# Loads of context and tokens first, bank copies on two engines in two attentions, and a new issue order in a fused four-layer attention kernel

### What is the reference?

```python
# L0: queries from x; keys and values from ctx and x (256 keys); 16 heads of 16
attn = softmax(where(mask, q @ k.T / 16, -inf)); h = attn @ v @ out_w + out_b + x
x = gelu(rmsnorm(h) @ mlp_w1 + mlp_b1) @ mlp_w2 + mlp_b2 + x
# L1: 32 query heads on 8 key heads of 8, keys and values from ctx (128 keys)
x = layernorm(softmax(q @ k.T / sqrt(8) + mask) @ v @ Wo + bo + x) * gamma + beta
# L2: token shift, five low-rank mixes, a state recurrence over the tokens, channel mix
s_new = k_l * v_l + w_l * s;  y_l = r_l @ (faaaa * k_l * v_l + s)
x = x + (groupnorm(y) * silu(g)) @ Wo.T;  x = x + sigmoid(xr @ fWr.T) * (relu(xk @ fWk.T)**2 @ fWv.T)
# L3: 16 heads of 16, keys and values from layernorm(ctx) (128 keys)
x = x + tanh(gate) * (softmax(q @ k.T / 4) @ v) @ Wo.T
```

### What does the change do?

The context and tokens of the first pair are issued ahead of the weights, which are split by query, key and value, and each first use waits for its own piece. The biases are split in the same way, so that the two rows for the values come first; the gate and the other rows come later. TensorE's first step waits for the identity alone, and constants that are used late are made later on VectorE; the matrix that spreads the values has two planes in place of eight, with the same products. In the first pair's layer 0 attention and in the last attention of the last pair, the bank copies alternate between ScalarE (even jobs) and VectorE (odd jobs). The waits for free score and output banks are worked out from the order of the stages. All four engines' orders are rewritten over the whole kernel; the extracts show the beginning and the end.

```diff
 
 PE_ORDER = """
-@start xT cT q0 k0l k0c v0c v0l k1 v1 @first scores0.0 aT turn0.0 scores0.4 turn0.1 turn0.2 turn0.3 weigh0.1 scores0.8
-weigh0.3 turn0.4 cT turn0.5 turn0.6 turn0.7 scores0.12 weigh0.5 turn0.8 turn0.9 weigh0.7 weigh0.9 turn0.10 turn0.11
-turn0.12 weigh0.11 turn0.13 turn0.14 turn0.15 weigh0.13 sum0 weigh0.15 o0 nT u0 u1 u2 u3 m2 x1T q1 scores1.0 xT q0 k0l
...
-xcT fr fk fv x4T q3 @end scores3.0 turn3.0 scores3.4 turn3.1 turn3.2 weigh3.1 turn3.3 turn3.4 weigh3.3 turn3.5 turn3.6
-weigh3.5 turn3.7 weigh3.7 sum3 o3
...
+@start xT cT q0 k0l k0c v0c k1 v0l @first aT @start v1 @first scores0.0 turn0.0 turn0.1 scores0.4 turn0.2 weigh0.1
+turn0.3 scores0.8 weigh0.3 cT turn0.4 turn0.5 turn0.6 turn0.7 scores0.12 weigh0.5 turn0.8 weigh0.7 turn0.9 turn0.10
+weigh0.9 turn0.11 turn0.12 turn0.13 weigh0.11 turn0.14 turn0.15 weigh0.13 sum0 weigh0.15 o0 nT u0 u1 u2 u3 m2 x1T q1
+scores1.0 xT q0 k0l turn1.0 scores1.4 turn1.1 k0c weigh1.0 turn1.2 turn1.3 weigh1.1 v0c weigh1.2 turn1.4 scores1.8
...
+@end scores3.0 turn3.0 scores3.4 turn3.1 turn3.2 turn3.3 weigh3.1 turn3.4 weigh3.3 turn3.5 turn3.6 turn3.7 weigh3.5
+weigh3.7 sum3 o3
...
 ACT_ORDER = """
-@start xT k0l k0c k1 @first aT exps0.0 exps0.1 turn0.0 exps0.2 exps0.3 turn0.1 turn0.2 turn0.3 exps0.4 exps0.5 exps0.6
-turn0.4 exps0.7 exps0.8 turn0.5 turn0.6 exps0.9 turn0.7 turn0.8 turn0.9 exps0.10 exps0.11 turn0.10 exps0.12 turn0.11
...
-turn3.6 xaT turn3.7 sum3 t d1 k2 d2 decay r2 g2 yT yn ynT xcT fr fk x4T q3 @end exps3.0 exps3.1 turn3.0 exps3.2
...
+@start xT k0l k0c k1 @first aT exps0.0 exps0.1 exps0.2 exps0.3 turn0.0 turn0.2 exps0.4 exps0.5 exps0.6 exps0.7 turn0.4
+turn0.6 exps0.8 exps0.9 exps0.10 turn0.8 exps0.11 exps0.12 exps0.13 turn0.10 exps0.14 exps0.15 turn0.12 turn0.14 sum0
+hn apply0 u0 u1 u2 u3 x1T xT exps1.0 exps1.1 k0l exps1.2 exps1.3 k0c exps1.4 exps1.5 exps1.6 exps1.7 exps1.8 exps1.9
...
+x4T q3 @end exps3.0 exps3.1 turn3.0 exps3.2 exps3.3 turn3.2 exps3.4 exps3.5 exps3.6 exps3.7 turn3.4 turn3.6 sum3
...
-vr1 bonus g2 vr2 vr3 vr4 vr5 vr6 vr7 yT yn y2 o2 norm4 apply4 shift0 fv @end mask3.0 mask3.1 mask3.2 mask3.3 mask3.4
-mask3.5 mask3.6 mask3.7 inv3 sum3 o3
...
+vr2 vr3 vr4 vr5 vr6 vr7 bonus g2 yT yn y2 o2 norm4 apply4 shift0 fv @end mask3.0 mask3.1 mask3.2 mask3.3 turn3.1
+mask3.4 mask3.5 mask3.6 mask3.7 turn3.3 turn3.5 inv3 turn3.7 sum3 o3
...
@@ -309,13 +307,24 @@
 EMPTIES.update({("turn", layer, n): {0: "A", 1: "D", 3: "A"}[layer] for layer in NJ for n in range(NJ[layer])})
+TURNED = {("first", 0): "AD", ("end", 3): "AD"}
+
+
+def emptier(phase, name):
+
+    engines = TURNED.get((phase, name[1])) if name[0] == "turn" else None
+    return engines[name[2] % len(engines)] if engines else EMPTIES[name]
+
+
 PRODUCTS = [s for s in ORDER["PE"] if s[2] in EMPTIES]
 MADE = {s: n for n, s in enumerate(PRODUCTS)}
 LEFT = {s: n for e, name in (("A", "ACT"), ("D", "DVE"))
-        for n, s in enumerate(s for s in ORDER[name] if EMPTIES.get(s[2]) == e)}
+        for n, s in enumerate(s for s in ORDER[name] if s[2] in EMPTIES and emptier(s[0], s[2]) == e)}
 assert len(LEFT) == len(MADE) == len(PRODUCTS)
-IN_ORDER = {"start": [], "first": [0, 1], "second": [0, 1], "steady": [0, 3, 1], "closing": [0, 3, 1], "last": [3], "end": [3]}
+STAGES = {"start": [], "first": [0, 1], "second": [0, "r", 1], "steady": [0, 3, "r", 1],
+          "closing": [0, 3, "r", 1], "last": [3, "r"], "end": [3]}
+IN_ORDER = {p: [stage for stage in STAGES[p] if stage != "r"] for p in PHASES}
...
@@ -384,6 +393,17 @@
     return earlier, TIMES["steady"] - 1 if earlier == "steady" else None
 
 
+def stage_before(phase, i, stage):
+
+    k = STAGES[phase].index(stage)
+    while k == 0:
+        if phase == "first":
+            return None
+        phase, i = phase_before(phase, i)
+        k = len(STAGES[phase])
+    return phase, i, STAGES[phase][k - 1]
+
@@ -574,12 +596,6 @@
 
         @block.sync
         def _(sp):
-            sp.dma_start(W0t[:, 0:qkv], wl0[:, 0:qkv]).then_inc(s_w, 16)
-            sp.dma_start(colt[:, :, :], cols).then_inc(s_w, 16)
-            sp.dma_start(rowt[:, :, :], rows.partition_broadcast(P)).then_inc(s_w, 16)
-            sp.dma_start(gate_t[:, 0:1], gate.partition_broadcast(P)).then_inc(s_w, 16)
-
@@ -620,7 +636,16 @@
                         sp.dma_start(tile[to:to + 16, at:at + CT * C], w[of:of + 16, at:at + CT * C]).then_inc(signal, 16)
 
             program("start", None)
+            sp.dma_start(W0t[:, 0:CT * C], wl0[:, 0:CT * C]).then_inc(s_wq, 16)
+            sp.dma_start(W0t[:, CT * C:2 * CT * C], wl0[:, CT * C:2 * CT * C]).then_inc(s_wk, 16)
+            sp.dma_start(colt[:, :, :], cols).then_inc(s_w, 16)
+            sp.dma_start(W0t[:, 2 * CT * C:qkv], wl0[:, 2 * CT * C:qkv]).then_inc(s_wv, 16)
+            for n in (ROWS.index("v0_b"), ROWS.index("v1_b")):
+                sp.dma_start(rowt[:, n:n + 1, :], rows[:, n:n + 1, :].partition_broadcast(P)).then_inc(s_row, 16)
             sp.dma_start(W1t[:, :], wl1).then_inc(s_w1, 16)
+            sp.dma_start(gate_t[:, 0:1], gate.partition_broadcast(P)).then_inc(s_gate, 16)
+            sp.wait_ge(s_wv, 16)
+            sp.dma_start(rowt[:, 1:len(ROWS) - 1, :], rows[:, 1:len(ROWS) - 1, :].partition_broadcast(P)).then_inc(s_rows, 16)
...
@@ -648,8 +673,7 @@
 
         @block.tensor
         def _(pe):
-            pe.wait_ge(s_setup_d, 4)
-            pe.wait_ge(s_w, WEIGHTS_IN)
+            pe.wait_ge(s_const, 2)
...
@@ -690,6 +714,24 @@
+                def score_banks_free(stage):
+
+                    last = stage_before(phase, i, stage)
+                    if last is not None:
+                        p, k, done = last
+                        if done == "r":
+                            pe.wait_ge(sems["kv"], counts(p, k)[0]("kv"))
+                        else:
+                            pe.wait_ge(sems["masked"], counts(p, k)[0]("masked", FIRST[p][done] + NJ[done]))
+
+                def output_bank_free(stage):
+
+                    last = stage_before(phase, i, stage)
+                    if last is not None:
+                        p, k, done = last
+                        name = "y" if done == "r" else f"attn{done}"
+                        pe.wait_ge(sems[name], counts(p, k)[0](name))
...
-                    if layer == 1 and n == 0 and phase != "first":
-                        pe.wait_ge(sems["kv"], turn("kv"))
-                    elif phase == "end" and n == 0:
-                        pe.wait_ge(sems["kv"], before("kv"))
-                    elif g >= QUAD:
+                    if n == 0:
+                        score_banks_free(layer)
+                    else:
                         pe.wait_ge(sems["masked"], turn("masked", g))
-                    elif phase != "first":
-                        pe.wait_ge(sems["masked"], before("masked"))
...
@@ -734,24 +772,14 @@
-                    if layer == 0 and n == 1 and phase != "first":
-                        pe.wait_ge(sems["attn1"], before("attn1"))
-                    if layer == 3 and n == 1:
-                        if phase == "last":
-                            pe.wait_ge(sems["attn1"], before("attn1"))
-                        elif phase == "end":
-                            pe.wait_ge(sems["y"], before("y"))
-                        else:
-                            pe.wait_ge(sems["attn0"], turn("attn0"))
-                    if layer == 1 and n == 0:
-                        if phase == "first":
-                            pe.wait_ge(sems["attn0"], turn("attn0"))
-                        else:
-                            pe.wait_ge(sems["y"], turn("y"))
+                    if n == (0 if layer == 1 else 1):
+                        output_bank_free(layer)
                     if layer != 1 and n % 2 == 0:
                         return
-                    turned = ("turn", layer, n)
-                    pe.wait_ge(leaves(turned), left(turned))
+                    for m in (n,) if layer == 1 else (n - 1, n):
+                        turned = ("turn", layer, m)
+                        if m == n or emptier(phase, turned) != emptier(phase, ("turn", layer, n)):
+                            pe.wait_ge(leaves(turned, phase), left(turned))
...
@@ -830,15 +855,25 @@
                         transposes("cT", CX)
                     elif step == "q0":
                         pe.wait_ge(leaves("xT"), left("xT"))
+                        if phase == "start":
+                            pe.wait_ge(s_wq, 16)
                         channel_major("q0", W0["q"], xT)
                     elif step == "k0c":
                         pe.wait_ge(leaves("cT"), left("cT"))
+                        if phase == "start":
+                            pe.wait_ge(s_wk, 16)
                         channel_major("k0c", W0["k"], cT)
...
@@ -979,9 +1015,8 @@
 
         @block.scalar
         def _(act):
-            act.wait_ge(s_w, WEIGHTS_IN)
             act.wait_ge(s_const, 3)
```

(79 more changed lines are left out.)

377 lines of the change are left out of this document (189 added, 188 removed).

### What does the profiler show before the change?

How to read it: one execution, slowest core, us unless ns; L and a number is a source line. 1 busy time by engine, 2 the same in 40 slices (tenths; PEclk the granted TensorE clock), 3 DMA queues, 4 the chain that set the end, 5 groups by cost and what they waited for, 6 DMA issues and landing times.

```text
span 1126.1 us, 23973 instructions
## 1 busy us (share of the span) xinstructions
PE 980.3 (87%) x7776; PEld 699.8 (62%) x7776; DVE 806.4 (72%) x3113; ACT 739.1 (66%) x2675; POOL 256.7 (23%) x349
## 2 busy tenths in 40 slices
PE   5779898998999899998999899998999899888356
PEld 4456566765766577665767577665766577556144
DVE  3408758886878776977878777987878776966623
ACT  1828853887658973788658983887658973881116
POOL 3102304031320413032321413031311413120300
PEclk9889999999999999999999999999999999989576
DMA  9100000000010000000010001000010000000000
GB/s 303 41 1 17 6 1 24 2 8 2 2 33 8 2 2 20 16 8 1 2 33 8 2 2 28 7 8 2 1 33 8 2 2 10 2 3 10 0 1 10
DMA packets 18091, 18.90 MB, mean 17 GB/s; under 512 B 7216, under 2 KB 16432, under 8 KB 17712
## 3 DMA queue, kind: packets, MB, share of 16 engines
q1 hardware_dynamic: 17968, 17.37, 5.1%
HBM read 15.27 MB, written 2.10 MB: 15 GB/s over the span
## 4 chain that ended last, share of the span: by engine, by line
PE 60%; DVE 14%; ACT 10%; issue 6%; POOL 2%; POOLq 0%; DVEq 0%; ACTq 0%
PE ring L678 16%; PE ring L688 15%; PE ring L730 9%; PE psS L719 5%; ACT E L1029 5%; DVE S L1213 3%; PE psO L764 2%; PE psO L772 2%; PE ring L897 2%; PE ring L669 2%; PE psO L805 2%; PE ring L887 1%; DVE slot L1389 1%; PE psS L788 1%; DVE SS L1432 1%
## 5 line engine op out<-in xcount | busy, mean ns | idle before, releaser
L1029 ACT ACTIVATE E<-S,nmax 128x128 f32<-128x128 f32 (+1 forms) x1024 | 423.7, 419 | 32.4 <-PE ring L730 21.3
L1213 DVE CUSTOM_DVE_ANT_0 S<-psS,mb 128x128 f32<-128x128 f32 (+1 forms) x1024 | 263.0, 319 | 39.8 <-ACT E L1029 17.2
L678 PE MATMUL ring<-slot,w_l 128*128 128x256 f32 x992 | 243.9, 393 | 16.5 <-ACT slot L990 12.3
L730 PE MATMUL ring<-ident,E 128*128 128x128 f32 x1280 | 202.3, 289 | 29.5 <-ACT E L1029 25.3
L678 PEld LDWEIGHTS ring<-slot,w_l 128*128 128x128 f32 x992 | 185.5, 195 | 54.8 <-ACT slot L990 14.6
L730 PEld LDWEIGHTS ring<-ident,E 128*128 128x128 f32 x1280 | 144.9, 145 | 101.8 <-ACT E L1029 63.0
L1029 ACT ACTIVATION_READ_ACCUMULATOR E<-S,nmax 128x1 f32 x1024 | 195.6, 191 | 0.0
L688 PE MATMUL ring<-w_l,slot 128*128 128x256 f32 (+1 forms) x640 | 155.1, 387 | 12.1 <-DVE slot L1453 4.7
L688 PEld LDWEIGHTS ring<-w_l,slot 128*128 128x128 f32 x640 | 116.3, 196 | 42.5 <-issue 8.8
L1016 ACT ACTIVATE ET<-ring 128x512 f32<-128x512 f32 x192 | 106.9, 587 | 17.2 <-PE ring L730 17.1
L719 PE MATMUL psS<-keys,slot 32*128 32x512 f32 (+1 forms) x768 | 97.3, 580 | 21.4 <-ACT ET L1016 12.8
(11 more groups left out here) (120 smaller groups left out, 1131.7 us busy)
## 6 DMA issues: line engine op xcount, KB each, us to landing
slot<-in_ctx SPq DMA_DIRECT2D x8, 256.0 KB, 2.8
slot<-in_x SPq DMA_DIRECT2D x8, 256.0 KB, 2.8
w_l<-in_wl SPq DMA_DIRECT2D x1, 2048.0 KB, 10.7
out<-slot SPq DMA_DIRECT2D x8, 256.0 KB, 2.1
w_l<-in_wl SPq DMA_DIRECT2D x2, 768.0 KB, 6.6
w_l<-in_wl SPq DMA_DIRECT2D x1, 1152.0 KB, 8.5
m0i<-in_m SPq DMA_DIRECT2D x8, 128.0 KB, 3.1
mb<-in_m SPq DMA_DIRECT2D x8, 128.0 KB, 2.5
```

Source lines behind the costliest of these rows:

```text
L678: m = pe.matmul(b[:, a, :], w[:, k, m0 + a * P:m0 + (a + 1) * P], src[:, k, :], start=(k == 0), stop=(k == kt - 1))
L730: m = pe.transpose(b[:, k, :], E[:, g % RING_E, k * P:(k + 1) * P], ident[:, :])
L1029: ins = act.activation(E[:, g % RING_E, h * w:(h + 1) * w], S[:, g % RING_S, h * w:(h + 1) * w], ACT.Exp, bias=nmax[:, g % 4, h:h + 1], sc ...
L1213: ins = dve.tensor_tensor_reduce(S[:, g % RING_S, h * w:(h + 1) * w], psS[g % QUAD][:, h * w:(h + 1) * w], bias[:, bb, :], -1.0, HUGE, ALU ...
```

### How fast was the old version?

| what | before |
|---|---|
| median of 3 runs | 1128.26 us |
| the profiled execution's own time, its span | 1128.1 us, 1126.1 us |
| granted TensorE clock, mean, of the profiled execution | 0.955 |
| TensorE matmuls busy | 980.3 us (87%) |
| VectorE busy | 806.4 us (72%) |
| ScalarE busy | 739.1 us (66%) |
| GpSimd busy | 256.7 us (23%) |
| a 256 KB transfer of tokens, median of 8 from issue to landing | 2.8 us |

### What did the forecast say?

The prediction took data waits to bound the front, ScalarE the first attention and TensorE the middle. Its terms gave 1128.3 - 6 - 4 - 2 - 5 = 1111 us, with 1101 to 1120 us in 8 of 10 cases.

### What happened to the run time?

The edit hardly moved the run time (-0.42%).

The kernel after takes 1123.84 us (median of 20 runs, 1119.97 to 1127.33), the kernel before 1127.85 us (median of 20 runs, 1125.79 to 1135.13). The ratio is 0.9958, with a 95% interval of 0.9943 to 0.9973: faster by 4.0 us between the medians. The forecast was 1111 us, 17 us faster, with 1120 us as the upper end of its range.

What follows compares the result with a forecast made beforehand.

Steps and rivals of the forecast that it cites:

- 6 us at the start: Front: context and tokens loaded first land tokens at about 4.5 us; 6 us gained, not 6.5, as ScalarE's copy awaits columns.
- 4 in the first attention: First attention, set by ScalarE: eight of sixteen bank copies move to VectorE, 4.7 us leave ScalarE, about 4 us gained.
- 2 in the last attention: Last attention: four copies of 0.59 us leave ScalarE's chain, 2.4 us, less a slower last copy; 2 us gained.
- 5 from the new order in the middle: Middle, nearly TensorE alone: no work removed; the new order wins some of 39 us of idle time, counted as 5 us.
- The way to the other side: Five steady pairs: later weighing holds buffers longer, ScalarE stalls, 3.5 us lost per pair, about 1133 us; chance of slower 0.03.

### Why was the prediction wrong, point by point?

The prediction added four gains: 6 us at the start, 4 in the first attention, 2 in the last attention and 5 from the new order in the middle, 17 us in all. The medians show 4.0 us (1127.85 to 1123.84 us). What was won came from the start, 2.5 to 3.2 us, and from the last attention, about 1 us. The main cause of the miss is that the middle gave nothing net in place of 5 us, and the first attention nothing that shows in place of 4; the start gave half.

- **The middle, forecast 5 us, measured none: this is the step that failed most.** The forecast took 39 us of idle time on TensorE in a stretch of 560 us as room for the new order to win, and set 5 us without a row that says which waits would go. With the order of before put back over the whole middle the kernel took 1122.56 us (1120.59 to 1126.80), no more than the kernel after with 1123.84. But the new order does act, in both directions. Compared step by step, the lead over the kernel before grows from 3.9 us in the second pair to 8.5 in the fifth, and 5.6 us of it go in the sixth, which lasts 130.3 us in place of 124.7. With only the late half of the order put back, the kernel took 1118.91 us, ratio 0.9931 [0.9912, 0.9950] against 0.9958 [0.9943, 0.9973] for the change as it was made, and the lead stayed at 7.2 to 7.3 us up to the last attention. So by the traces the early half wins about as much as the late half loses; the intervals of the total times overlap slightly. In the sixth pair TensorE's busy time and clock are the same with either late order (118.78 and 118.33 us, 0.99); its idle time is 11.2 us with the new one and 7.7 with the old, and more than half of the difference is waiting for exponentials and copies of ScalarE (7.5 us in eleven waits against 5.1 in six). Which step in the lists does it was not isolated. The pattern isn't chance of a run: all five traces with the new order throughout win 4.3 to 4.8 us between the sums of the second and the fifth pair and lose 4.2 to 5.6 us in the sixth. The clock has a smaller part: the trace that lost 4.2 us kept a granted clock of 1.00 in the sixth pair, the others had a low stretch there. And of the early gain some 1.6 us can be clock, an estimate: from 240 to 280 us it was granted 0.96 in both kernels with the old order there and 1.00 in the six with the new one. Whether the order raised the clock there was not tested apart.

- **The way to the other side named in the prediction,** that ScalarE would stall and each of five pairs lose 3.5 us, for about 1133 us (its terms add up to 1133.8), has its counterpart in one pair, the sixth, which lost 5.6 us while TensorE waited for ScalarE. Whether buffers held longer were the reason, as the prediction had it, no run tells.

- **The first attention, forecast 4 us, measured nothing at a like clock.** The step was: ScalarE is busy 24.72 of 28 us, so copies taken off it come out of the time. The load did fall, to 20.67 us, but the stretch from first exponential to sum went only from 27.61 to 27.15 us, and the granted clock there rose from 0.88 to 0.94. With the copies and the order of that attention put back it took 26.39 us at a clock of 0.95, with ScalarE at 25.57 us of a window of 32; with both as changed, three traces at the same clock took 26.53 to 27.15 us. So taking the load off the fullest engine did not shorten the stretch. With the copies shared, no engine has more than 20.67 of 28 us: TensorE 20.44, VectorE 19.35, ScalarE 20.67. The time then lies in the round from scores over masks, exponentials, transpositions and copies back to the scores. That last sentence is argued, not shown: moving a transposition ahead of a stop in TensorE's list shortened the first six exponentials to 9.77 us, from 10.44 to 11.07 at the same clock, but from first exponential to sum it took 26.54 us, as the others.

- **The start, forecast 6 us, measured 3.2 us at the end of the first exponential.** The mechanism was right and the term was mis-sized. The tokens landed as forecast, and TensorE transposed them at 4.36 us in place of 11.01, 6.65 us earlier; the queries started at 10.32 us in place of 12.78, 2.46 us earlier. Two waits took the rest. The first is that for the columns. The prediction did say that ScalarE's first copy waits for them, sixth in the queue, but it took off only half a microsecond. The columns, 27 KB, landed 5.1 us after their issue, behind the broadcast of the mask and two pieces of the weights. The second was not in the prediction: ScalarE's load of its table, 1.28 us, began only then. In the kernel before it ran at 5.64 us, ahead of the tanh of the gate, while ScalarE had nothing else to do; the change put that tanh later, and the load came to stand between the columns and the first copy. From the start of the transposition to that of the queries it took 1.77 us before and 5.96 after. With the columns loaded first and the mask's broadcast put behind the weights it was 3.14 us, the load still among them; the queries started at 7.97 us, and the kernel took 1121.33 us, ratio 0.9942 [0.9923, 0.9961]. So the columns cost 2.8 us and the load nearly all of the 1.4 that are left. The traces show the cause; that the total gains by the columns is not shown, since the interval overlaps with 0.9943 to 0.9973 of the change as it was made, and no run put the tanh back. The Trainium skill's page "DMA: Bandwidth & Descriptors", section "Queues, rings and completion order", says that each DMA engine takes descriptors in ring order, and that the increment of the semaphore lands only after that engine's earlier writes. By that a small transfer behind large ones is late whatever its size, and the traces agree: 5.1 us for 27 KB, against 4.9 us for the 128 KB of the mask ahead of it, and 1.6 us for the same 27 KB when they went first. The 3.2 us are not firm either: in six traces with this order of loads the first exponential ended 1.5 to 3.2 us earlier than before.

- **The last attention, forecast 2 us, measured 1.1 us at a like clock.** The path was right, and the term was half of what was set. It went from 19.88 to 18.26 us, but the granted clock was 0.66 before and 0.83 after. With the copies and that attention's order put back it took 19.38 us at a clock of 0.74, and the kernel 1125.44 us in place of 1123.84; with them as changed a trace at 0.73 took 18.25 us. No other pair is in work there any more, and ScalarE holds 17.08 of 20 us with the copies and 15.05 without.

- **The sum.** 3.2 + 0.5 + 1.6 is 5.3 us against 4.9 in the two traces at the last sum; the middle accounts for the small rest, and the medians give 4.0. In the terms of the two attentions the clock has a share.

### What carries over to other kernels?

The fullest engine of a stretch need not set its time: taking 4 us off ScalarE, busy 24.72 of 28 us, gave nothing at a like clock where three engines work in a round, while 2 us off it at the end, where VectorE had little to do, gave 1.1. When loads are moved forward, follow each first consumer to the last of its operands: the smallest transfer, 27 KB behind the large ones, set the start. When a first operation is moved back, ask what it did on the side: the tanh of the gate had hidden a table load of 1.28 us. A new issue order over a whole kernel should be judged by how much earlier each step ends than before, since a total of nothing can hide some 4 us won in one half and lost in the other, and then the better half can be kept (1118.91 us). And compare a stretch between two traces only where its granted clock is alike.

### What did the runs show of the hardware that was not expected?

- ScalarE's table load can hide in a wait or stand behind it. In the kernel before it ran from 5.64 to 6.92 us, while the first operation, the tanh of the gate, began only at 8.63, when the gate had landed. In the kernel after it began at 8.37 us, when the columns had landed, and with the columns loaded first at 6.03 us, when the transposition was done; each time the first copy came 1.3 us later, and that lay on the path. In the traces the load stands behind a wait that is an instruction of its own (until 8.34 us in the kernel after) and ahead of one that the operation itself carries (that for the gate). The Trainium skill's page "ScalarE: Activation LUTs", section "What ACT_TABLE_LOAD costs", gives 1283 ns for the load and 1380 ns for a drain with it; the traces agree on the load (1.28 us) and show no drain behind it, for the copy started at 9.67 us, 0.01 us after the load ended, and 22 of the 26 loads in the kernel after have the next operation as close.
- The clock of TensorE fell to 1.2 GHz from 2.4 in short stretches. Some lie at the same steps whenever the order is the same: from 755 to 775 us the granted clock was 0.91 in both traces with the old order over the whole middle and 1.00 in all five with the new one throughout. Others come and go with the same instructions: from 110 to 130 us the granted clock was 1.00 in the kernel before and 0.74 in a run with the same order of work there, which lost 4.7 us; in the first attention, with the same lists, 0.95 in one run and 0.84 in another, where the stretch from first exponential to sum took 31.09 us in place of 27.15. Single traces thus differ by several microseconds in places that no edit touched, as much as this change is worth in all.
